# Splitting the first layer's attention front by halves of the tokens, with a new order of the work on all engines

## What was changed

The norm scales, the key projection, the query projection, the split into parts, the writes of the parts and GpSimd's and VectorE's last parts are each done once for each half of the tokens; layer 0's keys and queries of the second half get PSUM banks of their own. The query stacks of layer 0 and both stacks of layer 1 are laid out half first, so that a transfer writes one contiguous run to each partition; the key stack of layer 0 keeps its layout. Among the transfers, the issue of layer 1's bias table and its reads stands later in SyncE's list. All five lists of steps are new, from the front to the end, and the bank numbers with them.

```diff
@@ -34,104 +34,107 @@
 
 ORDER = {
     "SP": """
-        x:0 x:1 front:1 rows bias:0 rest part:0,0,1,0 part:0,0,1,1 stk:0,1,1,0,0 stk:0,1,1,0,1 stk:0,0,1,0,0
-        stk:0,1,1,0,2 stk:0,0,1,0,1 stk:0,0,1,0,2 stk:0,1,1,1,0 part:0,0,1,2 stk:0,0,1,1,0 stk:0,1,1,1,1 bcw
...
+        x:0 x:1 front:1 rows bias:0 rest part:0,0,1,0 part:0,0,1,1 stk:0,0,1,0,0 stk:0,0,1,0,1 stk:0,0,1,1,0 bcw
+        part:0,1,1,1 stk:0,0,1,1,1 stk:0,0,1,0,2 part:0,1,1,0 part:0,0,1,2 stk:0,1,1,1,0 bcl:0 stk:0,1,1,1,1
+        stk:0,1,1,0,0 stk:0,1,1,0,1 stk:0,0,1,2,0 part:0,1,1,2 bcl:1 bcl:2 bcl:3 stk:0,1,1,0,2 stk:0,1,1,2,0 bias:6
+        weights:0,0 weights:0,1 weights:0,2 weights:0,3 weights:0,4 bcl:4 weights:0,5 weights:0,6 bcl:5 weights:0,7
+        bcl:6 bcl:7 bcl:8 bcl:9 bcl:10 bias:7,0 bcl:11 bias:7,1 bias:7,2 bcl:12 bias:7,3 bcl:13 bcl:14 bcl:15
...
     "PE": """
-        bvec turnhh:0@4 turnhh:1@0 projv:0,0 kproj:0@0 qproj:0 turnx:0 bc@4 delta@2 projv:0,1 bias:5,0@4 bias:5,1@3
-        max:0,0@0 max:0,1@6 max:0,2@2 max:0,3@0 max:0,4@6 turn:0,0,0 max:0,5@2 max:0,6@0 turn:0,0,1 unit:0,0@6
...
-        mm2:1,1,25 pv:1,3@2 mm2:1,1,26 mm2:1,1,27 max:1,12@6 pv:1,4@3 out:1,0,2 max:1,13@0 mm2:1,1,28@4 tp:10@2
-        out:1,0,3 mm2:1,1,29 max:1,14@6 mm2:1,1,30 tp:11@0 flatT:1,0 mm2:1,1,31 max:1,15@2 tp:12@6 attout:1,0 pv:1,5@0
-        tp:13@6 out:1,1,0 tp:14@2 tp:15@0 out:1,1,1 pv:1,6@4 pv:1,7@0 out:1,1,2 out:1,1,3 flatT:1,1 attout:1,1
+        bvec turnhh:0@4 turnhh:1@0 projv:0,0 kproj:0@2 qproj:0 turnx:0 kproj:1@0 bc@4 projv:0,1 qproj:1 delta@4
+        bias:5,0@0 bias:5,1@1 max:0,0@2 max:0,1@6 max:0,2@0 max:0,3@2 max:0,4@6 turn:0,0,0 max:0,5@0 max:0,6@2
+        turn:0,0,1 unit:0,0@6 unit:0,1@0 turn:0,0,2 max:0,7@2 unit:0,2@0 unit:0,3@6 pv:0,0@4 unit:0,4@0 pv:0,1@6
...
+        mm2:1,1,8@3 mm2:1,1,9 mm2:1,1,10 mm2:1,1,11 mm2:1,1,12@4 out:1,0,2 mm2:1,1,13 tp:7@6 mm2:1,1,14 mm2:1,1,15
+        max:1,11@0 tp:8@2 max:1,12@6 pv:1,3@4 tp:9@0 mm2:1,1,16@4 mm2:1,1,17 mm2:1,1,18 mm2:1,1,19 tp:10@2 max:1,13@0
+        pv:1,4@4 out:1,0,3 tp:11@6 mm2:1,1,20@4 flatT:1,0 max:1,14@0 mm2:1,1,21 mm2:1,1,22 max:1,15@2 mm2:1,1,23
+        pv:1,5@6 tp:12@0 attout:1,0 mm2:1,1,24@4 mm2:1,1,25 tp:13@6 tp:14@0 out:1,1,0 tp:15@2 pv:1,6@6 mm2:1,1,26
+        out:1,1,1 pv:1,7@7 out:1,1,2 mm2:1,1,27 mm2:1,1,28@6 mm2:1,1,29 out:1,1,3 mm2:1,1,30 mm2:1,1,31 flatT:1,1
+        attout:1,1
     """,
     "ACT": """
-        front:0 table:1 pads:0 pads:1 rates turnhh:0 turnhh:1 norm qk:0 turnx:0 part:0,0,0,0 kmid:0 qmid:0 bc
-        part:0,0,0,1 stk:0,0,0,0,0 stk:0,0,0,0,1 part:0,0,0,2 stk:0,0,0,0,2 stk:0,1,0,0,0 stk:0,0,0,1,0 bias:1
-        stk:0,1,0,0,1 stk:0,0,0,1,1 stk:0,0,0,2,0 bias:3 delta stk:0,1,0,2,0 stk:0,1,0,1,0 stk:0,1,0,0,2 stk:0,1,0,1,1
...
-        table:0 exp1:3 exp1:4 exp1:5 exp1:6 tp:4 osb:1,0,1 exp1:7 tp:6 exp1:8 osb:1,0,2 exp1:9 tp:8 exp1:10 exp1:11
-        osb:1,0,3 osb:1,1,0 exp1:12 tp:10 exp1:13 exp1:14 tp:12 exp1:15 osb:1,1,1 upd:1,1 tp:14 osb:1,1,2 osb:1,1,3
+        front:0 table:1 pads:0 pads:1 rates turnhh:0 norm turnhh:1 qk:0,0 kmid:0,0 turnx:0 part:0,0,0,0 qk:0,1
+        qmid:0,0 bc part:0,0,0,1 kmid:0,1 stk:0,0,0,0,0 stk:0,0,0,0,1 bias:1 part:0,0,0,2 stk:0,0,0,0,2 stk:0,0,0,1,0
+        stk:0,0,0,1,1 bias:3 delta part:0,1,0,0 qmid:0,1 stk:0,0,0,2,0 part:0,1,0,1 dA:0 dA:1 dA:2 dA:3 stk:0,1,0,0,0
+        part:0,1,0,2 stk:0,1,0,1,0 stk:0,1,0,0,1 stk:0,1,0,1,1 stk:0,1,0,0,2 turn:0,0,0 stk:0,1,0,2,0 turn:0,0,1
...
     "POOL": """
-        consts qzero norm bias:1 bias:11 pads klast:0 bias:13 residual ystart mparts:0,0,0 mparts:0,0,1 mparts:0,0,2
-        stC:0 mparts:0,0,3 stC:1 mparts:0,1,0 mparts:0,1,1 unit:0,10 unit:0,11 mparts:0,1,2 attout:0,0 stC:2 stC:3
...
+        consts qzero norm:0 norm:1 bias:1 bias:11 residual bias:13 pads klast:0,0 klast:0,1 ystart mparts:0,0,0
+        mparts:0,0,1 mparts:0,0,2 mparts:0,0,3 stC:0 stC:1 mparts:0,1,0 mparts:0,1,1 unit:0,10 unit:0,11 mparts:0,1,2
+        unit:0,14 stC:2 unit:0,15 stC:3 attout:0,0 mparts:0,1,3 unit:0,18 unit:0,19 stC:4 unit:0,22 stC:5 stC:6 stC:7
+        stC:8 qclear unit:0,23 stC:9 stC:10 stC:11 attout:0,1 stC:12 stC:13 stC:14 stC:15 norm1:0 q2:1,0 klast:1,0
...
     """,
     "DVE": """
-        zeros bvec norm:0,0 norm:0,1 norm:1 hh:0 hh:1 norm:2 rates projv:0,0 qhead:0 kres:0 qk:0 bias:12 q2:0
-        projv:0,1 bias:2 bias:4 dt bias:5,0 bias:5,1 max:0,0 max:0,1 max:0,2 max:0,3 max:0,4 stB:0 max:0,5 scan:0
...
-        add:1,1,5 max:1,11 tp:9 out:1,0,1 add:1,1,6 max:1,12 out:1,0,2 max:1,13 out:1,0,3 max:1,14 flatT:1,0 tp:11
-        max:1,15 attout:1,0 add:1,1,7 upd:1,0 tp:13 out:1,1,0 tp:15 out:1,1,1 out:1,1,2 out:1,1,3 flatT:1,1 attout:1,1
-        upd:1,1
+        zeros bvec norm:0,0 norm:0,1 norm:1,0 norm:1,1 hh:0 rates hh:1 norm:2 projv:0,0 kres:0,0 qhead:0,0 bias:12
+        qk:0,0 kres:0,1 q2:0,0 projv:0,1 qhead:0,1 bias:2 qk:0,1 bias:4 dt bias:5,0 stB:0 bias:5,1 q2:0,1 max:0,0
...
+        out:1,0,1 add:1,1,1 max:1,10 add:1,1,2 out:1,0,2 tp:7 add:1,1,3 max:1,11 max:1,12 tp:9 add:1,1,4 max:1,13
+        out:1,0,3 tp:11 max:1,14 add:1,1,5 flatT:1,0 max:1,15 attout:1,0 upd:1,0 tp:13 out:1,1,0 tp:15 out:1,1,1
+        out:1,1,2 add:1,1,6 out:1,1,3 add:1,1,7 flatT:1,1 attout:1,1 upd:1,1
     """,
 }
 
@@ -236,11 +239,11 @@
 
         PAIRS = H // 2
         stack_words = sb("stack_words", [P, 2, PAIRS * T // 2])
-        keys0, queries0 = (stack_words[:, b, :].bitcast(BF16).rearrange("p (t c) -> p t c", t=PAIRS) for b in range(2))
-        keys1 = stack_words[:, 0, :].bitcast(BF16).rearrange("p (t b c) -> p t b c", t=PAIRS, b=HALVES)
+        keys0 = stack_words[:, 0, :].bitcast(BF16).rearrange("p (t c) -> p t c", t=PAIRS)
+        queries0 = stack_words[:, 1, :].bitcast(BF16).rearrange("p (b t c) -> p b t c", t=PAIRS, b=HALVES)
+        keys1 = stack_words[:, 0, :].bitcast(BF16).rearrange("p (b t c) -> p b t c", t=PAIRS, b=HALVES)
         queries1_words = stack_words[:, 1, 0:PAIRS * HALVES * P // 2]
...
-        queries1 = queries1_words.bitcast(BF16).rearrange("p (t c) -> p t c", t=PAIRS)
-        stack_k, stack_q = (keys0, keys1), (queries0, queries1)
...
@@ -515,20 +525,15 @@
 
         def part_scr(l, a, qk, part):
 
-            return (scr_parts0[qk, part, a] if l == 0 else
-                    scr_parts1[a, part, :, 0:HW] if qk else scr_parts1[a, part, :, HW:HW + P])
+            return scr_parts0[qk, part, a] if l == 0 else scr_parts1[qk][a, part]
 
         def part_out(engine, issue, l, a, qk, part):
 
             engine.wait_ge(((q_head, q_mid, q_last), (k_head, k_mid, k_last))[qk][part][l], a + 1)
             src = (qpart, kpart)[qk][part]
-            if l == 0:
-                issue(scr_parts0[qk, part].rearrange("h p c -> p h c"), src[:].rearrange("p (h c) -> p h c", h=HALVES))\
-                    .then_inc(part_written[qk][part], 16)
-                return
-            if a:
-                engine.wait_ge(part_written[qk][part], 32)
-            issue(part_scr(1, a, qk, part), src[:, (queries(1, a), half(a))[qk]]).then_inc(part_written[qk][part], 16)
+            if l or a:
+                engine.wait_ge(part_written[qk][part], 16 * (HALVES * l + a))
+            issue(part_scr(l, a, qk, part), src[:, half(a) if qk else queries(l, a)]).then_inc(part_written[qk][part], 16)
 
         def stack_in(engine, issue, l, a, qk, part, i):
 
...
@@ -538,14 +543,15 @@
                 engine.wait_ge(s2_ps[0], len(units[0]))
                 if not qk:
                     engine.wait_ge(queries_clear, 1)
-            engine.wait_ge(part_written[qk][part], 16 * (l * (a + 1) + 1))
+            engine.wait_ge(part_written[qk][part], 16 * (HALVES * l + a + 1))
             row = (Q_PARTS, K_PARTS)[qk][part][i]
-            if l == 0:
-                dst = (queries0, keys0)[qk][:, :, half(a)]
+            src = part_scr(l, a, qk, part)
+            if (l, qk) == (0, 1):
+                dst, src = keys0[:, :, half(a)], src.rearrange("(r t) c -> r t c", t=PAIRS)
             else:
-                dst = keys1[:, :, 1 - a, :] if qk else queries1[:, :, tile(a)]
-            issue(dst[row:P:ROWS], part_scr(l, a, qk, part).rearrange("(r t) c -> r t c", t=PAIRS))\
-                .then_inc((stacked0, stacked1)[l][a], 16)
+                dst = keys1[:, 1 - a] if qk else (queries0, queries1)[l][:, a]
+                dst, src = dst.rearrange("p t c -> p (t c)"), src.rearrange("(r t) c -> r (t c)", t=PAIRS)
+            issue(dst[row:P:ROWS], src).then_inc((stacked0, stacked1)[l][a], 16)
 
         NARROW = NC + 2 * D
 
...
@@ -690,15 +696,15 @@
                     pe.wait_ge(small_free, small("turnx", 1, a))
                     return xnT[1][:, half(1 - a)]
 
-                def all_keys():
-                    pe.wait_ge(hT_ready, HALVES)
+                def first_keys(a):
+                    pe.wait_ge(hT_ready, a + 1)
                     pe.wait_ge(pads_ready[0], 3)
-                    bank_wait(pe, ("kproj", 0))
```

(97 more changed lines are left out.)

148 lines of the change are left out of this document (72 added, 76 removed).

## What the kernel has to compute

```python
# x: (4, 512, 128)
for layer in (0, 1):
    xn = layernorm(x)
    # layer 0: s = selective state scan of xn (16 states); layer 1: s = gated attention
    # with a bias by distance (16 heads of 8, given offsets only)
    s = branch_s(layer, xn)
    # layer 0: g = silu(causal attention block + top-2 of 8 experts, FFN 512)
    # layer 1: g = silu(top-2 of 8 experts, FFN 512)
    g = silu(branch_g(layer, xn))
    x = x + s * g

# the part the change acts on, layer 0:
h = layernorm(xn) * ln1_g + ln1_b
q, k, v = h @ Wq + bq, h @ Wk + bk, h @ Wv + bv      # 16 heads of 8
attn = softmax(where(causal, q @ k.T / sqrt(8), -inf))
```

## Where the time went without the edit

| what | before |
|---|---|
| time, median of 3 | 206.1 us (205.82 to 228.72) |
| the profiled execution, its own time | 205.99 us |
| its span, slowest core (all cores) | 204.2 us (201.1 to 204.2) |
| TensorE matmul busy | 177.0 us, 87% |
| VectorE busy | 153.4 us, 75% |
| ScalarE busy | 137.5 us, 67% |
| GpSimd busy | 63.3 us, 31% |

### One profiled run, no edit

The page is one execution under the profiler, slowest core; times in us unless marked ns, Lnnn a source line. Parts: engine busy times, 40 slices in busy tenths (PEclk is TensorE's granted clock), DMA queues, the critical chain, the costliest instruction groups (busy, mean ns, idle before and its releaser), DMA issues.

```text
span 204.2 us, 4526 instructions; the slowest of 8 cores (201.1 to 204.2 us)
## 1 busy us (share of the span) xinstructions
PE 177.0 (87%) x1548; PEld 132.9 (65%) x1548; DVE 153.4 (75%) x395; ACT 137.5 (67%) x250; POOL 63.3 (31%) x86
## 2 busy tenths in 40 slices
PE   1097039999889999999999999999999999999971
PEld 0053012444435467987888987999999898787851
DVE  4527189999989999832699999456848728999953
ACT  4055244585368998997889995612785999896930
POOL 8366800432007966224166534110302000000000
PEclk9999755999969999999999999999999999999996
DMA  5622759999940899996035241378732320000000
GB/s 113 189 69 77 190 147 239 313 260 279 266 161 3 124 166 329 230 352 245 5 104 196 112 142 64 105 148 194 234 84 67 80 67 0 0 5 0 3 16 13
DMA packets 21590, 27.53 MB, mean 135 GB/s; under 512 B 4864, under 2 KB 12936, under 8 KB 21568
## 3 DMA queue, kind: packets, MB, share of 16 engines
q1 hardware_dynamic: 18880, 25.92, 46.7%
q10 hardware_dynamic: 2688, 1.32, 2.5%
HBM read 25.62 MB, written 1.61 MB: 133 GB/s over the span
## 4 chain that ended last, share of the span: by engine, by line
PE 75%; DVE 11%; issue 3%; POOL 3%; ACT 3%; ACTq 2%; DMA 2%; DVEq 0%; POOLq 0%
PE ps L895 20%; PE ps L878 13%; PE ps L882 7%; PE ps L817 7%; PE ps L797 5%; PE ps L750 3%; PE ps L653 3%; DVE maxq L1425 3%; PE ps L785 2%; PE ps L647 2%; PE ps L757 2%; PE ps L740 2%; DMA front<-in_front 2%; ACTq L547 1%; PE ps L764 1%
## 5 line engine op out<-in xcount | busy, mean ns | idle before, releaser
L895 PE MATMUL ps<-w2s,mid 128*128 128x128 f32 x384 | 51.2, 278 | 0.1
L895 PEld LDWEIGHTS ps<-w2s,mid 128*128 128x128 f32 x384 | 47.2, 192 | 3.4 <-issue 2.0
L1251 POOL TENSOR_TENSOR ssm<-ssm 128x512 f32<-128x512 f32 x16 | 25.5, 1596 | 28.8 <-DVE ssm L1507 28.4
L878 PE MATMUL ps<-h2T,w1s 128*128 128x256 f32 x128 | 32.8, 387 | 0.0
L1079 ACT ACTIVATE mid<-ps,rest 128x256 f32<-128x256 f32 x64 | 26.3, 480 | 5.9 <-PE ps L895 3.0
L1425 DVE TENSOR_REDUCE maxq<-ps 128x2 f32<-128x256 f32 (+3 forms) x32 | 24.9, 818 | 1.5 <-PE ps L750 1.4
L1023 ACT ACTIVATE probs_all<-ps 128x768 f32<-128x768 f32 (+1 forms) x24 | 20.4, 880 | 6.5 <-PE ps L785 6.3
L878 PEld LDWEIGHTS ps<-h2T,w1s 128*128 128x128 f32 x128 | 21.7, 190 | 3.6 <-ACT mid L1079 0.5
L971 ACT ACT_TABLE_LOAD x17 | 21.8, 1283 | 1.6 <-PEq L1695 1.3
L1568 DVE SCALAR_TENSOR_TENSOR acc<-ps,wts,acc 128x128 f32<-128x128 f32 x46 | 14.5, 345 | 10.4 <-PE ps L895 8.8
L1501 DVE TENSOR_TENSOR_SCAN ssm<-ssm,bc_mem 128x512 f32<-128x512 f32 x16 | 19.8, 1248 | 0.1
(11 more groups left out here) (203 smaller groups left out, 258.9 us busy)
## 6 DMA issues: line engine op xcount, KB each, us to landing
bc_mem<-scr_bc SPq DMA_DIRECT2D x16, 512.0 KB, 9.4
w1s<-in_w SPq DMA_DIRECT2D x16, 256.0 KB, 7.6
w2s<-in_w SPq DMA_DIRECT2D x16, 256.0 KB, 8.5
bias_kT<-scr SPq DMA_DIRECT2D x4, 1024.0 KB, 16.7
stack_words<-scr_parts SPq DMA_DIRECT2D x24, 64.0 KB, 2.6
stack_words<-scr_parts ACTq DMA_DIRECT2D x12, 64.0 KB, 3.6
rest<-in_rest SPq DMA_DIRECT2D x1, 472.0 KB
scr_parts<-kpart SPq DMA_DIRECT2D x3, 128.0 KB, 2.0
```

The source lines that it names most:

```text
L878: ins = nc.tensor.matmul(ps[:, bank, 0:HW], w1s[:, e, tile(n % FT)], h2T[:, half(a)], start=True, stop=True)
L895: ins = nc.tensor.matmul(ps[:, out_bank(l, a, e), tile(i)], mid[:, m + P * i:m + P * (i + 1)], w2s[:, e, ft, :], start=(ft == 0 and i == 0 ...
L1251: nc.gpsimd.tensor_tensor(y, y, h_buf[:, m % SB, :], ALU.add).then_inc(y_added, 1)
```

## On the chip

Run time went up by 7.1%.

The changed kernel takes 222.3 us (median of 4 runs, 219.37 to 224.07) against 205.99 us for the kernel before in the same job: ratio 1.071, 95% interval 1.0573 to 1.0847. The ratio leaves out executions more than 1.5% above the fastest of the same kernel, two of the four here (222.88 and 224.07 us), so it gives 15 us where the medians give 16. The kernel was forecast to be about 4 us faster and is 15 to 16 us slower. The profiled execution took 221.72 us; its slowest core, core 1, has a span of 219.9 us.

A forecast was written before the change was run, and what follows sets the result against it. The prediction took TensorE to set the time, with only its idle time at the two ends to win: 206.1 us less 3 for the earlier scores and 1.3 for the tail gives 201.8 us, range 198.5 to 205.5 us.

The forecast's parts named there:

- What bounds the kernel: Whole kernel: TensorE sets the time, busy 31.89 of 32 us from 140 to 172 us; only idle time at both ends can be won.
- The bias chain would free the scores near 27 us: Front: ScalarE's exponential starts near 19.7 us instead of 23.83, five transfers fewer ahead; scores free from this side near 27 us.
- The stacks of keys and queries, which the scores read, would be there near 28 us: Front: key head about 1 us earlier, half 0's stack near 28 us; first scores start about 3 us earlier.
- As VectorE and TensorE are nearly full behind the scores, most of the earlier start would reach the end: After the first scores: most of their roughly 3 us earlier start reaches the end of the kernel.
- More and smaller instructions would cost little: Split steps: more and smaller instructions cost little off TensorE; no separate term in the sum.
- The tail: Last 32 us, TensorE idle for 5.0: more expert matmuls kept back fill gaps, gaining 1 to 1.5 us.
- The rival named for the other side: Earlier scores only pull maxima ahead of scans, experts start no sooner, tail waits 1.5 us more: 207.6 us.

## Afterwards

### Why the prediction was wrong

**Main cause.** The kernel became slower by its new lists of steps, not by the split into halves. The code of the change under the old lists, with the two halves' writes kept apart, took 206.86 us against 206.81 us for the kernel before (ratio 1.0015, 0.9972 to 1.0058); the same code under its own lists took 222.3 us. Of that, about 5 us is the place of the four 1 MB reads of layer 1's bias table between loads of the scan's rows (sixteen loads of 0.5 MB, one for each of VectorE's row products, which the scans work on): with them behind all row loads the kernel took 216.8 us (ratio 1.0488, 1.0405 to 1.0572, against 1.071, 1.0573 to 1.0847; 4.6 us by the ratios, 5.5 by the medians), and TensorE's idle time from 100 to 140 us on the slowest core went from 5.1 to 0.3 us. With that, and with the first row product moved behind the first seven maxima, the last query part of half 1 ahead of it and the last key stack of half 0 ahead of the row loads, it took 213.9 us, where the intervals overlap. The last 7 us are in the rest of the new lists and were not divided by runs. The trace of that kernel puts much of them ahead of the experts: TensorE is idle for 4.5 us from 60 to 80 us, against 0.3 in the kernel before, and the stretch from the first score to the first expert matmul is 50.3 us long in the median of the cores, against 41.8.

**What bounds the kernel.** The forecast said that TensorE sets the time and that its idle time is what can change. That held in the main: on the slowest core of each kernel TensorE is idle for 10.5 us more (37.7 against 27.2) and busy for 5.2 us more (182.2 against 177.0), at a mean clock of 0.932 against 0.949. But the forecast looked for idle time only where there was some, at the two ends, and took the full stretch between for granted. A list that keeps TensorE full for over a hundred microseconds is a result of the order, and the change replaced that order.

**The bias chain would free the scores near 27 us.** About right. The exponential started at 20.9 us (19.7 forecast, 23.8 before), and TensorE's bias matmuls ended at 28.2 us, 2.8 us earlier than before. The forecast counted five of ScalarE's transfers fewer ahead of the exponential; the lists have four fewer, 4 instead of 8.

**The stacks of keys and queries, which the scores read, would be there near 28 us.** Wrong: the first score started at 31.5 us on the slowest core, behind a stack transfer, and at 31.0 us in the median of the cores against 30.2 before. The last key stack of half 0 was issued behind the first load of rows (0.5 MB), and more row loads joined it. With the stack ahead of these loads, together with the other repairs of the front, the first scores started at 28.2 us in the median.

**As VectorE and TensorE are nearly full behind the scores, most of the earlier start would reach the end.** This step failed, and in both kinds of list. With the halves under the old lists and their writes apart the first score came 1.3 us earlier in the median (28.9 against 30.2 us), and the experts started at 72.4 us instead of 72.0, at the same total time. The forecast moved the scores alone; the stretch behind them also needs the scan's rows, whose first load stayed where it was. On three of the eight cores VectorE was through its first maxima and then waited 1.4 to 1.7 us for that load, a wait that the kernel before does not have, and TensorE in turn waited for maxima. In the median the first row product started at 35.9 us, against 36.1 before. On four others, without this wait, the stretch from the first score to the first expert kept about its old length (41.5 to 42.9 us, against 41.1 to 42.7), so there the earlier start did reach the experts. What the eighth core lost (44.4 us) was not traced. That VectorE is nearly full (17.2 of 18 us from 42 to 60 us on one core) does not by itself take an earlier start away; and a later one does go through: with the halves' writes next to each other the scores started 5.0 us later, the experts 4.4 us, and the kernel ended 4.9 us later.

In the new lists the stretch itself grew, to 48.9 to 53.2 us, and the experts started at 82.3 us in the median. Part of it is VectorE's list, which has 7 row products and 6 scans ahead of the routing of the first half where the old one has 4 and 4; by the durations of this trace (0.68 and 1.21 us) the five additional steps are 3 x 0.68 + 2 x 1.21 = 4.5 us. But the last of them cannot have held up the routing: on the slowest core VectorE stood still for 1.70 us ahead of it, waiting for TensorE. What TensorE had in front was its own new list: 23 score units ahead of the first expert instead of 20, and a product of probabilities and values that waited for GpSimd's masks (1.13 us, with GpSimd busy for 3.7 of the 3.8 us up to 78.1). In the old list that product stands behind the routing. How much of the ten microseconds is each was not tried.

**More and smaller instructions would cost little.** Right only while the two halves' writes stand apart: then the time was the same (206.86 against 206.81 us). With the writes next to each other it was 211.58 us, as each write of half 1 waits for that of half 0 and ScalarE with it.

**The clock.** No term of the forecast had it. On the slowest core TensorE was busy for only 15.9 of the 20 us from 60 to 80; near 78 us, over 4 us ahead of the first expert matmul, the granted clock fell to half (0.50 from 78 to 80 us), and it came back near 88 us. Windows of the changed kernel, core 1:

```profile
76.00:82.00 6.00, 4.47 (x38) 2.47 (x38) 4.76 (x6) 3.32 (x6) 3.75 (x5) 0.63 0.30 90
82.00:88.00 6.00, 6.00 (x18) 4.88 (x18) 2.68 (x10) 5.02 (x9) 2.75 (x3) 0.52 0.24 87
88.00:94.00 6.00, 6.00 (x44) 5.53 (x43) 5.86 (x11) 4.79 (x9) 1.65 (x1) 1.00 0.00 0
```

Ten expert matmuls in a row took 4.47 us there, and 2.36 us in the kernel before at the full clock. Those ten alone are 2.1 of the 5.2 us that TensorE is busy longer. From 70 to 94 us the mean clock is 0.79 on five of the eight cores, 0.93 on one and 1.00 on two; in the kernel before it is 1.00 on all eight. What the low clock costs apart from the idle time was not tried. In the Trainium skill, TensorE: Matmul & The Clock Gate, section What's actually happening, the clock has two states, 1.2 and 2.4 GHz; the rows agree, 0.52 in one stretch, close to 1.2 GHz, and 1.00, or 2.4 GHz, in the next.

**The tail.** Right: TensorE's idle time in the last 32 us fell from 5.2 to 3.8 us, 1.4 us of the 1 to 1.5 forecast. It was the smallest term.

**The rival named for the other side** (maxima pulled ahead of the scans, the experts no sooner, the tail longer, 207.6 us) had half of the mechanism, experts that gain nothing. It had the direction of the list wrong, since more row products and scans stand ahead of the routing and of the expert additions, not fewer; its longer tail did not come; and it was 15 us short. The row loads were in neither story: the diff showed the table reads moved in between them, and the forecast put them at nothing without a reason.

### What to carry to other kernels

Where each engine works through a fixed list, compare for each gate (first maxima, first routing, first expert addition) what the old and the new list have ahead of it, and price a step that waits for a transfer by the landing time of that transfer, not by its own 0.7 us. A large transfer must be placed by what the next transfer behind it is needed for: the same four reads between the same row loads cost nothing in one list (ratio 1.0016) and about 5 us in the other. An earlier start of a stage is worth only as much as everything else that the stage needs comes earlier too, here the first load of rows; and a split of code should be timed with the old order first, before a new order hides what it does.

### What the runs showed of the hardware

With the table reads behind all row loads, a row load of 0.5 MB landed in 4.6 us in the median (3.4 to 9.0 us, slowest core); behind reads of the bias table, which take 17.5 us in the median, single row loads took 18.9 to 20.2 us. The write of one 64 KB part took 7.7 us while row and weight loads kept the DMA share at 1.0, where the key parts' writes have a median of 1.8 us. And the clock fell to half on a TensorE that had been busy for 15.9 of 20 us, and stayed there from 82 to 87 us of unbroken matmuls. Two cores of the same execution had more idle time from 70 to 94 us (4.1 and 4.7 us, against 3.4 us on the slowest) and kept the full clock; what decides between them these rows do not show.
